# Scaling of the next rope input, tile by tile between the maxima, and of the feed-forward rows in two halves

### What does this kernel compute?

```python
x = L0_attn_a_x                                    # (8, 512, 128) float32
x = x + attn_a(layernorm(x))                       # windowed attention, 16 heads, heads mixed
x = x + ffn(layernorm(x))
x = x + attn_b(layernorm(x))                       # rope attention, below
x = x + ffn(layernorm(x))

def layernorm(x):                                  # m, v: mean and variance over the last axis
    return (x - m) / sqrt(v + 1e-5)

def attn_b(x):                                     # 16 heads of 64
    q, k, v = split(x @ wqkv)
    q, k = rope(q), rope(k)
    probs = softmax(q @ k.T / 8 + causal)
    return (probs @ v).reshape(b, s, 1024) @ wo

def ffn(x):                                        # 64 slots, top 8
    h = gelu(concat([x, slot_mean]) @ w1 + b1)
    alpha = one_hot_weights(top_k((h @ w2 + b2) / (abs(tau) + 0.1), 8))
    slot_input = einsum('bts,btd->bsd', alpha, x)  # then a gated update, attention between slots, norm
    ...
    return (alpha @ slot_values) @ wo + bo
```

### What was edited?

Of the four tiles of the next rope input, the first is scaled right behind the maxima of group 0 in step 3, the second behind those of group 1, the last two behind those of group 2. The feed-forward rows are scaled in two halves of four tiles, with a semaphore that counts halves: on GpSimd both in phase 2, on VectorE one in phase 2 and one in phase 3. TensorE waits for each half ahead of its transposes.

```diff
+            def dve_tiles(self, dve, call, src, dst, tiles):
+                _, moments, _, rstd = self.bufs
+                dve.wait_ge(self.rstd, call + 1)
+                for t in tiles:
+                    ins = nc.vector.tensor_scalar(dst(t), src(t), moments[:, t, 0:1], rstd[:, t:t + 1],
+                                                  ALU.subtract, ALU.mult)
+                if self.n - 1 in tiles:
+                    ins.then_inc(self.done, 1)
...
+        s_rows = sem("ffn_rows_scaled")
...
+        def scale_rows(engine, queue, k, m):
+
+            _, moments, _, rstd = fnorm.bufs
+            queue.wait_ge(fnorm.rstd, k + 1)
+            for t in range(m * TILES, (m + 1) * TILES):
+                ins = engine.tensor_scalar(rows1[:, t, 0:D], ffn_rows(k)(t), moments[:, t, 0:1], rstd[:, t:t + 1],
+                                           ALU.subtract, ALU.mult)
+            ins.then_inc(s_rows, 1)
...
                 if k == LAST:
                     pe.wait_ge(halfnorm[m].done, 1)
-                elif m == 0:
-                    pe.wait_ge(fnorm.done, k + 1)
+                else:
+                    pe.wait_ge(s_rows, 2 * k + m + 1)
...
             if j == 2 and k < POOL_TASKS:
-                fnorm.pool_apply(pool, k, ffn_rows(k), lambda t: rows1[:, t, 0:D])
+                for m in range(2):
+                    scale_rows(nc.gpsimd, pool, k, m)
...
             if j == 2 and POOL_TASKS <= k < LAST:
-                fnorm.dve_apply(dve, k, ffn_rows(k), lambda t: rows1[:, t, 0:D])
+                scale_rows(nc.vector, dve, k, 0)
+            if j == 3 and POOL_TASKS <= k < LAST:
+                scale_rows(nc.vector, dve, k, 1)
...
                             maxima(b, p, n)
                             if n == 1 and p == 2 and not final:
                                 norm.dve_moments(dve, b + 1, src(b + 1))
-
-                        if p == 3 and not final:
-                            norm.dve_apply(dve, b + 1, src(b + 1), lambda t: xn[:, t, :])
+                            if p == 3 and not final:
+                                norm.dve_tiles(dve, b + 1, src(b + 1), lambda t: xn[:, t, :], [range(0, 1), range(1, 2), range(2, 4)][n])
+
                         in_turn(b, p, before, final, rows, share_ctx, keep_probT, keep_input, rotate,
                                 side)
```

### What does the profiler show before the change?

One profiled execution on the slowest core, in us unless ns is written; L12 is line 12 of the kernel. 1 busy time (PEld: TensorE's weight loads), 2 busy tenths in 40 slices (PEclk: granted clock), 3 DMA queues, 4 the chain that ended last, 5 costly groups with the idle time before them and its releaser, 6 DMA issues.

```text
span 1451.8 us, 27164 instructions
## 1 busy us (share of the span) xinstructions
PE 1353.4 (93%) x10211; PEld 1043.0 (72%) x10211; DVE 857.8 (59%) x2172; ACT 835.3 (58%) x2128; POOL 375.8 (26%) x401
## 2 busy tenths in 40 slices
PE   5999999999999996899999899999899999899987
PEld 4778878797887874577777667777567677667664
DVE  3436255454635456786775686675685766686533
ACT  3453353626345332688587587676676785776741
POOL 1114141223304113432332232232232223223010
PEclk9999999999999998899999999999999999999998
DMA  5510000000000001111111011011011111011000
GB/s 173 98 55 30 1 1 1 1 1 1 2 1 1 1 1 58 59 44 37 38 59 44 16 59 44 24 66 52 16 52 45 37 59 52 30 38 51 16 1 15
DMA packets 38480, 50.20 MB, mean 35 GB/s; under 512 B 7696, under 2 KB 19792, under 8 KB 37968
## 3 DMA queue, kind: packets, MB, share of 16 engines
q1 hardware_dynamic: 36736, 47.16, 9.8%
q10 hardware_dynamic: 1616, 1.32, 0.3%
HBM read 10.70 MB, written 4.19 MB: 10 GB/s over the span
## 4 chain that ended last, share of the span: by engine, by line
PE 40%; DVE 11%; ACT 6%; issue 3%; POOL 2%; DMA 0%; SPq 0%; POOLq 0%; DVEq 0%; PEldq 0%
PE bank L1609 9%; PE bank L1657 7%; PE bank L1639 7%; PE bank L1592 4%; PE bank L1693 4%; DVE r_ntop L1845 3%; ACT r_prob L1735 3%; PE bank L1588 2%; PE bank L1632 2%; DVE r_by_cos L1836 1%; POOL r_crossed L1782 1%; PE bank L1617 1%; DVE r_ctxT L1879 1%; DVE r_kT L1827 1%; DVE r_xn L224 1%
## 5 line engine op out<-in xcount | busy, mean ns | idle before, releaser
L1735 ACT ACTIVATE r_prob<-bank,r_ntop 128x512 f32<-128x512 f32 (+3 forms) x512 | 264.5, 525 | 230.4 <-DVE r_ntop L1845 228.9
L1845 DVE TENSOR_REDUCE r_ntop<-bank 128x1 f32<-128x512 f32 (+3 forms) x512 | 220.7, 482 | 73.0 <-PE bank L1617 72.0
L1782 POOL TENSOR_TENSOR r_crossed<-r_crossed,rope_sb 128x512 f32<-128x512 f32 x128 | 169.5, 1327 | 250.8 <-DMA r_crossed<-r_straight 250.6
L1609 PE MATMUL bank<-r_kT,r_qT 64*128 64x256 f32 (+1 forms) x1536 | 195.4, 373 | 29.8 <-ACT r_prob L1735 29.1
L1609 PEld LDWEIGHTS bank<-r_kT,r_qT 64*128 64x128 f32 x1536 | 128.2, 190 | 74.3 <-issue 68.1
L1639 PE MATMUL bank<-ident,r_prob 128*128 128x128 f32 x1280 | 178.8, 279 | 0.3 <-ACT r_ctxT L1746 0.3
L1639 PEld LDWEIGHTS bank<-ident,r_prob 128*128 128x128 f32 x1280 | 146.1, 142 | 20.9 <-issue 11.2
L1192 ACT ACTIVATE prob<-shifted 128x392 f32<-128x392 f32 x64 | 34.5, 540 | 206.0 <-DVE shifted L1344 206.0
L1657 PE MATMUL bank<-r_probT,r_vals 128*64 128x512 f32 (+3 forms) x1024 | 152.0, 439 | 0.0
L1751 ACT ACTIVATE r_probT<-bank 128x512 f32<-128x512 f32 x256 | 147.5, 609 | 2.8 <-PE bank L1639 2.8
L1657 PEld LDWEIGHTS bank<-r_probT,r_vals 128*64 128x64 f32 x1024 | 67.8, 136 | 91.4 <-issue 82.0
(11 more groups left out here) (248 smaller groups left out, 2368.7 us busy)
## 6 DMA issues: line engine op xcount, KB each, us to landing
r_crossed<-r_straight SPq DMA_DIRECT2D x256, 128.0 KB, 2.0
wqkv_sb<-in_L_attn_a_w_qkv_dram SPq DMA_DIRECT2D x1, 1536.0 KB, 7.9
wide<-in_L_attn_b_wqkv_dram SPq DMA_DIRECT2D x3, 512.0 KB, 3.5
out_dram<-x SPq DMA_DIRECT2D x6, 256.0 KB, 2.8
unmixed<-cmat SPq DMA_DIRECT2D x8, 128.0 KB, 3.1
wide<-unmixed SPq DMA_DIRECT2D x1, 1024.0 KB, 4.7
mixed<-wide SPq DMA_DIRECT2D x1, 1024.0 KB, 4.3
cmat<-mixed SPq DMA_DIRECT2D x8, 128.0 KB, 5.7
```

The source lines that it names most:

```text
L1609: nc.tensor.matmul(dst[e][:, at + lo:at + hi], qT[rows[e], p, t * P:(t + 1) * P], kT[rows[e], p, lo:hi], start=(at + lo == 0), stop=False, ...
L1735: ins = nc.scalar.activation(prob[:, p % 2, e, OFF[t]:OFF[t] + w], SB[sring.slot((p, n, e))][:, at:at + w], ACT.Exp, bias=ntop[:, p % 2, e ...
L1782: nc.gpsimd.tensor_tensor(crossed[:, g % C, :], crossed[:, g % C, :], rope_sb[:, 1, :], ALU.mult)\
L1845: ins = nc.vector.tensor_reduce(ntop[:, p % 2, e, t:t + 1], SB[sring.slot((p, n, e))][:, at:at + w], AX_X, ALU.max, negate=True)
```

### How long did it take before?

| what | before |
| --- | --- |
| time, median of 3 runs (lowest, highest) | 1453.95 us (1453.41, 1458.9) |
| profiled execution: its time, its span | 1453.76 us, 1451.8 us |
| granted TensorE clock, mean of the span | 0.978 |
| PE busy | 1353.4 us, 93% |
| DVE, ACT, POOL busy | 857.8, 835.3, 375.8 us |
| chain that ended last: PE, DVE, ACT | 40%, 11%, 6% of the span |
| PE's waits at L1609 for ACT L1735, from 590 to 1413 us | 24.7 us in 21 waits, longest 5.2 us |
| three of these waits, which ended at 819.67, 1028.70 and 1238.46 us | 5.14, 5.15, 5.15 us |

### What was expected?

TensorE was taken to bound the kernel, its waits being what can be won. 3 x (3.2 + 2.8) = 18 us, plus at most 3 us elsewhere, less 3 us for moved waits: 1454 - 18 = 1436 us, range 1430 to 1447 us.

### Did it help?

New time over old: 0.9895, so faster.

| what | before | after |
| --- | --- | --- |
| time, median of 4 runs each (lowest, highest) | 1455.86 us (1453.41, 1458.9) | 1440.8 us (1435.44, 1441.16) |
| profiled execution: its time, its span | 1453.76, 1451.8 us | 1440.9, 1439.1 us |
| PE busy | 1353.4 us, 93% | 1357.6 us, 94% |
| DVE, ACT, POOL busy | 857.8, 835.3, 375.8 us | 850.5, 834.9, 376.1 us |
| first input transposes of the rope stage | 553.73 us | 562.24 us |

The ratio of the times is 0.9895, with a 95% interval from 0.9865 to 0.9925: the kernel is about 15 us faster. In the two profiled executions the rope stage is 21.10 us shorter, and the stage ahead of it, in which VectorE's order is the same, ends 8.5 us later. These readings of stages come from one trace of each kernel, here and in the experiments.

What follows compares the result with a forecast made beforehand.

Steps and rivals of the forecast that it cites:

- What bounds the time: TensorE's waits: at three places the 5.14 us wait for a score bank falls by 3.24 us to about 1.9 us.
- The clock: Behind each of three long waits, 6.3 us at a low granted clock would run at full clock, 2.8 us less.
- The small terms: Four other inputs and the stage's first rows give at most 3 us; 3 us come off for waits moving later.
- The way to the other side: Last two tiles delay the next transposes at seven inputs, 1.2 us each: 1462 us; slower by over 0.5%: 0.04.

### Why was the prediction right?

**What bounds the time.** It was said that TensorE's waits set what can be won, and that the long ones come from VectorE, which scaled four tiles of the next rope input ahead of the first maxima of the step. This held, and it is the main cause of the measured gain. In the kernel before TensorE waited 5.15 us for a score bank at each of three places, where an input and feed-forward rows are scaled in one step. In the changed kernel these waits are 1.9 us, together 9.8 us less; 3.24 us less at each was forecast, and 3.26 us came. With the tiles alone moved and the rows left whole, the waits are also 1.9 us, the rope stage is 18.1 of the full change's 21.1 us shorter, and the kernel took 1439.84 us for the 1440.8 us of the full change. With the rows halved and the tiles left ahead, the waits stay at 5.15 us and the time is 1451.89 us, for 1452.86 us of the kernel before (the median of 20 runs made beside this one; it is the one to compare these two kernels with).

**The clock: the term that was mis-sized.** The prediction took 6.3 us behind each long wait for slow and gave 2.8 us back at each of three places, 8.4 us, since a wait of 1.9 us would leave the clock whole. The three stretches gave back 1.4, 2.0 and 1.3 us, together 4.7 us. Three things had been missed. The stretches behind the long waits were not alike before: their granted clock was 0.72, 0.75 and 0.81, and the forecast took the first for all. The clock can fall behind a wait of 1.9 us too: at the first place it was 0.83 and eight transposes took 1.97 us in place of 1.09 us, while at the other two it was 1.00. The forecast had argued from a wait of 3.63 us behind which twelve matmuls still took 1.15 us, but that was a misreading: right behind these twelve the clock was 0.50, from 581 to 587 us, so no row had shown that a short wait leaves the clock whole. That it did at two of the three places was luck. And where it was whole, the time did not all come back, for VectorE now sat closer behind: TensorE waited 0.42 us for the first half of the rows, and the stretches were 9.27 us, for 8.96 us where nothing but the clock was repaired. What the clock alone costs before was measured by keeping TensorE busy with unused matmuls during the waits, in an unchanged order: 2.6, 2.3 and 1.6 us, on average 2.2 us, for the 2.8 us forecast. The Trainium skill, in "TensorE: Matmul & The Clock Gate", section "What's actually happening", knows two levels of this clock, half and full rate; the traces agree, with 2.08 and 1.15 us for the same twelve matmuls.

**The small terms.** 3 us were added for the other inputs and the first rows, and 3 us taken off for waits that move on. The first came to 4.6 us (3.3 and 1.3 us), and hardly anything moved on. Some 2.0 us more came mainly as two small waits that were gone (0.59 and 0.79 us before). They can't be put down to the change: in the trace before, an addition on VectorE took 1.51 and 1.71 us there beside a GpSimd multiply that had begun just ahead of it, and 0.68 us in every other trace, also where TensorE was only kept busy elsewhere. So the rope stage gave 21.1 us, some 19 us of them without these waits, for the 18 us forecast.

**The way to the other side.** It was that the last two tiles end too late for the next input's transposes and cost 1.2 us at each of seven inputs. It did not come: at the first long place they ended 0.8 us ahead of the transposes.

**The time.** 1436 us was forecast as the likeliest, in a range from 1430 to 1447 us; 1440.8 us was measured, inside it. That the total came so near is in part luck: the clock's term was 3.7 us too large, the 3 us taken off were not lost, and something outside the forecast took time back. The profiled execution has the stage ahead of the rope stage end 8.5 us later than before, with a granted clock of 0.68 between 60 and 80 us where the trace of before has 1.00. That the edit causes this is not shown. With the tiles alone moved the clock is low there too (0.65) and the stage ends at 562.96 us, though this kernel's program in that stage is the one of before; with the halves alone it is 0.67. With TensorE kept busy in the waits, and with the input scaled whole behind the first maxima, it is 1.00. The kernel before itself spread from 1449.15 to 1458.92 us over 20 runs. What sets the clock in that stretch stays open.

### What carries over to other kernels?

When one engine hands a buffer on to another in short turns, read what stands ahead of the hand-over in the slow engine's order: work that is needed only a step later belongs behind it, in pieces that fit the idle time there. Here moving 2.5 us of work, which had itself waited 0.75 us to start, behind the first maxima took 3.3 us off the wait at each of three places. Price the clock behind a long wait by an experiment that keeps the engine busy without changing the order, and give it back only as far as the engine behind it is not the next limit.

### What did the runs show of the hardware?

TensorE's low clock doesn't follow from the length of the wait ahead of it alone: it was low behind waits of 1.88 us (from 824 us, in the changed kernel), 2.18 us (TensorE kept busy in the long waits) and 3.03 us (the input whole behind the first maxima), and whole behind 1.89 us at two later places of the changed kernel. Nor do the first matmuls behind a wait show the clock of what follows: behind the wait of 3.63 us of the kernel before, twelve took 1.15 us at full rate, and the granted clock from 581 to 587 us was 0.50. A clock that is a little low is also free where another engine sets the pace: with the tiles of the input alone moved, the stretch behind the wait took 10.29 us at 0.83 and 10.28 us at 1.00.

Some of VectorE's operations stretch beside a GpSimd multiply. Of the 28 scalings of an input tile in the rope stage the slowest took 1335 ns before and 529 ns in the changed kernel, but there the addition of the rotation, which now stands beside GpSimd's multiply, takes 1.79 us in place of 0.68 us (timeline of POOL, kernel after):

```profile
822.71 1.26 POOL L1804 TENSOR_TENSOR r_crossed<-r_crossed,rope_sb 128x512 f32<-128x512 f32 x1
```

The delay of some 1.1 us moved from the scaling to the addition that now meets the multiply. The Trainium skill, in "SBUF — State Buffer", section "SBUF: two separate sides", says that the port pair that the two engines share is locked for a whole instruction by whichever starts first. The addition, with two SBUF inputs, began 0.03 us behind the multiply and ended 0.56 us behind its end, so the trace agrees. It agrees the other way round too. With the rows halved and the tiles left ahead, an addition that began at 1067.72 us, and one right behind it, took 0.68 us each, and the multiply that began during the first of them took 2.24 us in place of 1.27 us:

```profile
1067.91 2.24 POOL L1804 TENSOR_TENSOR r_crossed<-r_crossed,rope_sb 128x512 f32<-128x512 f32 x1 [4.12 <-DMA r_crossed<-r_straight]
```
